# A three-layer graph network on one core: edge-search sums on TensorE, scatters of 128 rows, the first product in three parts

## Chip, cores and metric

The kernel runs on one core of a Trainium2 chip. The metric is the device time of one execution in microseconds.

## What is computed

There are 3125 nodes with 256 features and 53125 edges sorted by target, each node with a loop of its own. A row norm and relu stand before each of two networks, and each network's result is added to its input.

```python
h = x @ W_in + b_in                                   # first network
for l in range(3):
    msgs = edge_weight[:, None] * h[col]
    pooled = segment_sum(msgs, row) + h
    hid = relu(bn_train(pooled @ W1[l] + b1[l]))
    h = relu(bn_train(hid @ W2[l] + b2[l]))
...
e = relu(edge_attr @ ee_w1 + ee_b1) @ ee_w2 + ee_b2   # second network
agg = segment_sum(x[src] + e, dst)
h = (1.0 + eps) * x + agg                             # then three dense maps with layer norms
```

## The kernel before

The sparse sums are dense products. GpSimd scatters the weight of each edge, one element per row of a table, into a zeroed matrix A_d in memory (3200 x 3128 float32, ones on its diagonal), and the count of each edge into C_d. The product of a layer reads A_d in 25 blocks of 128 rows (`k`) and two groups of columns (`g`: 3 pieces of 512 columns, then 4 of about 398) through `ring`, five slots that SyncE fills; TensorE multiplies the block with `h_nm`.

Two edges between the same nodes must become one element. So VectorE searches: for each distance d from 1 to 39 it compares all keys with the keys d further on (`eqD`), sums the hits into `dupD`, multiplies them with the weights (`ewD`) and sums these into `totD`. `tbl` and `totD` are turned by TensorE (L1307) and copied to `idxA` and `wS`, one column for each of 425 scatters of 125 rows (`column`, L471). Ahead of it VectorE tests whether the edges are sorted and spread as the fast path needs (`dstQ`, `nxtQ`, `farQ`, flag `general`). The input's norm and its map (L1282 to L1291, the input stage) run on ScalarE and TensorE while VectorE searches.

In the edge stage (`edges`) 104 groups of 512 edges are mapped and summed: SyncE loads a chunk, TensorE turns it (L1325), ScalarE copies it to `aT` (L1074), and so on, with four chunk buffers. ScalarE also issues the fills there: `clear_rows` writes a block of A_d in three DMAs, `clear_counts` one of C_d, one block after each group. Scatters into A_d wait for the fills of the rows they can touch (semaphores fl0 to fl4, five blocks each); for number j that is `rows_of_scatter(j)`. SyncE loads block k of A_d when scatter `last_scatter(k)` has landed.

The first layer's product is cut at block `KA`, so that the early blocks can be summed while GpSimd still scatters for the later ones. Between the cut's halves TensorE turns the tables for C_d (`turn_tables(6, ...)`).

After the last layer, `turn_last` turns blocks of PT, VectorE adds them to x and takes row statistics (`add_rows`, `second_stats`, `second_scales`), ScalarE norms a row block to `h1t` and rounds it (`h1hi`), VectorE takes the low part (`h1lo`) and adds the turned block to S_T (`own_term`). Then follows the product with C_d (L1507), two matmuls for each piece.

## Time and profile before

| what | value |
| --- | --- |
| median of 3 runs | 2431.53 us (2429.82 to 2431.66) |
| the profiled execution's own time | 2429.92 us |
| its span | 2428.2 us |
| mean granted clock of TensorE | 0.964 |
| busy: TensorE, GpSimd, VectorE, ScalarE | 2094.2, 1041.4, 839.2, 579.0 us |
| HBM read and written | 187.32 MB, 83.70 MB |

The span reaches from the first to the last instruction of the profiled execution. Busy times of different engines overlap; a busy engine need not be the one that sets the end. PEld is the load of TensorE's weights, which runs beside its matmuls.

### The profile page before, as it was taken

To read this page: it belongs to the slowest core of one execution; us is meant where nothing else is said; L and a number is where in the kernel's file an instruction comes from. 1 tells how busy PE (TensorE), PEld (TensorE's weight loads), DVE (VectorE), ACT (ScalarE), POOL (GpSimd) and SP (SyncE) were. 2 spreads that over 40 slices of the span, in tenths; PEclk is the share of its full clock that TensorE was granted. 3 is DMA by queue.
4 is the path that set the end of the run, shared out by engine and by line. 5 is a ranking of instruction groups with operands and counts; after the bars stand their busy time and mean duration, and the time that the engine had idled before them with its cause. 6 is when DMAs were issued, how large, how long until landed. Compare 5 with 4: busy or idle time off the path is not lost.

```text
span 2428.2 us, 20128 instructions
## 1 busy us (share of the span) xinstructions
PE 2094.2 (86%) x6940; PEld 1198.6 (49%) x6940; DVE 839.2 (35%) x1599; ACT 579.0 (24%) x1078; POOL 1041.4 (43%) x865
## 2 busy tenths in 40 slices
PE   0495777888995999899998999995998989999995
PEld 0253454555442555344554445543787435456664
DVE  2695454566820002200003000027232134345554
ACT  0133232344200001400005000045101244334442
POOL 0005787888887737777777777200000000000000
PEclk9999998999997999999999999996899999999998
DMA  5205999422352544255551555402693000000000
GB/s 195 61 1 175 337 351 353 119 41 38 95 143 81 149 149 117 50 147 147 155 155 15 144 149 156 151 0 106 203 341 122 0 1 1 9 7 7 7 12 14
DMA packets 110201, 273.36 MB, mean 113 GB/s; under 512 B 47053, under 2 KB 74462, under 8 KB 104723
## 3 DMA queue, kind: packets, MB, share of 16 engines
q1 hardware_dynamic: 68786, 190.54, 24.2%
q10 hardware_dynamic: 14112, 80.08, 8.7%
q0 software_dynamic: 27200, 1.41, 3.4%
q8 instruction: 59, 0.97, 0.2%
q14 instruction: 44, 0.35, 0.0%
HBM read 187.32 MB, written 83.70 MB: 112 GB/s over the span
## 4 chain that ended last, share of the span: by engine, by line
PE 61%; POOL 18%; DVE 9%; issue 6%; SPq 3%; ACT 2%; DMA 1%; DVEq 0%; POOLq 0%
PE bank L1455 29%; POOL A_d L471 18%; PE bank L1540 14%; PE bank L1424 5%; PE bank L1507 5%; PE bank L1528 3%; PE bank L1561 3%; DVE eqD L606 1%; SPq L320 1%; DVE totD L611 1%; DVE ewD L624 1%; DVE dupD L618 1%; PE bank L1406 1%; SPq L332 1%; ACT PT L1135 1%
## 5 line engine op out<-in xcount | busy, mean ns | idle before, releaser
L1455 PE MATMUL bank<-ring,h_nm 128*128 128x512 f32 (+2 forms) x2100 | 805.1, 542 | 32.6 <-DMA ring<-A_d 29.7
L471 POOL DMA_INDIRECT A_d<-wS,idxA x425 | 533.4, 1255 | 325.7 <-DVE wS L648 196.5
L1455 PEld LDWEIGHTS bank<-ring,h_nm 128*128 128x128 f32 x2100 | 396.7, 191 | 406.6 <-issue 200.7
L471 POOL DMA_INDIRECT C_d<-cnt,idxC x425 | 504.4, 1187 | 166.5 <-issue 129.3
L1540 PE MATMUL bank<-za,w 128*128 128x512 f32 (+2 forms) x896 | 341.2, 543 | 12.2 <-ACT za L1221 12.2
L1540 PEld LDWEIGHTS bank<-za,w 128*128 128x128 f32 x896 | 171.2, 192 | 180.3 <-issue 133.5
L1352 PE MATMUL bank<-emb,hot 128*128 128x512 f32 x416 | 126.9, 428 | 30.9 <-issue 24.4
L796 DVE BATCH_NORM_STATS2 bst<-HT 128x6 f32<-128x512 f32 (+2 forms) x42 | 26.3, 626 | 329.0 <-ACT HT L1123 329.0
L1081 ACT ACTIVATE emb<-bank 128x512 fp32r<-128x512 f32 x208 | 113.1, 597 | 112.2 <-PE bank L1338 112.1
L666 DVE SCALAR_TENSOR_TENSOR emb<-bank,emb 128x512 fp32r<-128x512 f32 x208 | 133.3, 682 | 17.2 <-ACT emb L1081 17.2
L1160 ACT COPY PT<-bank 128x512 f32<-128x512 f32 (+2 forms) x28 | 14.9, 532 | 512.3 <-PE bank L1455 512.3
L1507 PE MATMUL bank<-ring,h1hi 128*128 128x398 f32 (+1 forms) x350 | 129.6, 370 | 4.0 <-DMA ring<-C_d 2.6
L1507 PE MATMUL bank<-ring,h1lo 128*128 128x398 f32 (+1 forms) x350 | 129.1, 369 | 0.0
L659 DVE TENSOR_TENSOR hot<-iota,relT 128x512 fp32r<-128x512 f32 x104 | 72.0, 693 | 162.2 <-PE bank L1352 128.2
L1338 PE MATMUL bank<-ee,aT 64*128 64x256 f32 x832 | 125.5, 423 | 0.0
L948 DVE TENSOR_TENSOR acc<-acc,sq 128x512 f32<-128x512 f32 (+2 forms) x84 | 52.4, 624 | 206.3 <-ACT sq L1205 206.3
L1352 PEld LDWEIGHTS bank<-emb,hot 128*128 128x128 f32 x416 | 72.5, 194 | 80.3 <-issue 70.3
L830 DVE COPY h_nm<-bank 128x256 f32<-128x256 f32 (+1 forms) x50 | 21.1, 423 | 235.4 <-PE bank L1406 235.4
L1561 PE MATMUL bank<-w,zb 128*128 128x256 f32 (+1 forms) x400 | 93.0, 393 | 8.9 <-DVE y L966 5.1
L1338 PEld LDWEIGHTS bank<-ee,aT 64*128 64x128 f32 x832 | 75.5, 196 | 45.4 <-issue 39.7
L1325 PE MATMUL bank<-ident,chunk 128*128 128x128 f32 x208 | 42.7, 288 | 59.5 <-DMA chunk<-in_edge_attr 31.6
L1561 PEld LDWEIGHTS bank<-w,zb 128*128 128x128 f32 (+1 forms) x400 | 77.5, 194 | 25.7 <-issue 8.5
(203 smaller groups left out, 1971.1 us busy)
## 6 DMA issues: line engine op xcount, KB each, us to landing
ring<-A_d SPq DMA_DIRECT2D x75, 795.0 KB, 4.4
ring<-A_d SPq DMA_DIRECT2D x75, 768.0 KB, 4.3
C_d<-zt ACTq DMA_DIRECT2D x25, 1564.0 KB, 34.4
ring<-C_d SPq DMA_DIRECT2D x25, 795.0 KB, 4.4
ring<-C_d SPq DMA_DIRECT2D x25, 768.0 KB, 4.3
chunk<-in_edge_attr SPq DMA_DIRECT2D x103, 128.0 KB, 3.0
A_d<-wS,idxA POOLq DMA_INDIRECT x425, 3.7
C_d<-cnt,idxC POOLq DMA_INDIRECT x425, 2.8
```

The source lines that it names most:

```text
L471: pool.indirect_dma_start(dram[:, :], bass.IndirectOffsetOnAxis(ap=idx[:, j:j + 1], axis=0), values[:, j:j + 1], None).then_inc(S[f"{name} ...
L659: dve.tensor_tensor(hot[:, slot, :, :], iota[:, :].unsqueeze(1).to_broadcast([P, GT, P]), relT[:, :, ds(g, 1)].to_broadcast([P, GT, P]), A ...
L666: dve.scalar_tensor_tensor(emb[:, slot, 2 * r:2 * r + 2, 1, :], bank[2 + 2 * slot + r][:, :].rearrange("p (j f) -> p j f", j=2), 0.0, emb[ ...
L1081: act.activation(emb[:, g % 2, 2 * r:2 * r + 2, 0, :], bank[2 + 2 * (g % 2) + r][:, :].rearrange("p (j f) -> p j f", j=2), ACT.Relu).then_ ...
L1338: ins = pe.matmul(pair[h][:, r * D:r * D + D], aT[h * EA:h * EA + EA, g % 2, r, :], ee1[h * EA:h * EA + EA, :], start=False, stop=r == 1)
L1352: ins = pe.matmul(bank[6 + u % 2][:, :], hot[:, g % 2, j, :], emb[:, g % 2, j % 2 * 2 + j // 2, :, :].rearrange("p h f -> p (h f)"), start ...
L1424: ins = pe.matmul(bank[o_ % 8][:, 0:n], w[:, l, kk, m * P:m * P + P], src[:, kk, c0:c0 + n], start=kk == 0, stop=kk == DH - 1)
L1455: ins = pe.matmul(bank[q][:, 0:w], h_nm[:, k, m * P:m * P + P], ring[:, n_ % NSLOT, at:at + w], start=opens, stop=closes)
L1507: ins = pe.matmul(bank[q][:, 0:w], part_[:, k, m * P:m * P + P], ring[:, n_ % NSLOT, at:at + w].bitcast(F32R), start=k == 0 and h == 0, st ...
L1528: ins = pe.matmul(bank[n_ % CB][:, 0:w], w1[:, kk, oc * P:oc * P + P], S_T[:, kk, c0:c0 + w], start=kk == 0, stop=kk == DH - 1)
L1540: ins = pe.matmul(bank[n_ % CB][:, 0:w], w2[:, kk, oc * P:oc * P + P], za[:, kk, 0:w], start=kk == 0, stop=kk == KH - 1)
L1561: ins = pe.matmul(bank[6 + b % 2][0:r, 0:D], zb[p % 2][:, kk, at:at + r], w3[:, kk, :], start=kk == 0, stop=kk == KH - 1)
```

## The change

The search's two sums move from VectorE to TensorE: each `eqD` and each `ewD` is multiplied with an identity matrix and summed in banks 0 and 1. Rows of the search have 512 edges instead of 500, and the tables 128 rows: 416 scatters instead of 425. The three parts of the flag's test (`check_order`, `windows`, `take_flag`) stand between the distances, behind number 6, 10 and 13, and use `dH` in place of three loads of their own. The search stands ahead of the input's statistics, norm and map; the edge loads come first on SyncE's and ScalarE's queues, each as one wide transfer and two short ones, and the first fills wait for them. Fills of A_d follow every third group of edges, those of C_d every second from group 60. The first product goes in three parts of the blocks: 0 to 12, 13 to 19 and 20 to 24, each with both column groups; a second set of additions into PT follows. Behind the last layer, the row norm runs `AHEAD` = 7 blocks in front of the product with C_d and beside it.

```diff
-RP = 125
-SC = E // RP
+RP = 128
+SC = -(-E // RP)
 RE = 4 * RP
 NR = -(-E // RE)
+RESTE = E - (NR - 1) * RE
...
+AHEAD = 7
+CLEAR_AT = 60
...
-        KA = 20
+        PARTS = ((0, 13), (13, 20), (20, NB))
         def stream(product):
             n_ = product * 2 * NB
-            for k0, k1 in ((0, KA), (KA, NB)) if product == 0 else ((0, NB),):
+            for k0, k1 in PARTS if product == 0 else ((0, NB),):
...
+        def load_edges(eng, src, dest):
+            wide = bass.AP(tensor=src.tensor, offset=src.offset + RE - SEG, ap=[[RE, NR - 2], [1, HW]])
+            eng.dma_start(dest[1:NR - 1, :], wide).then_inc(S["pair_in"], 16)
+            eng.dma_start(dest[0:1, SEG:HW], src[0:HW - SEG].rearrange("(a e) -> a e", a=1)
+                          ).then_inc(S["pair_in"], 16)
+            eng.dma_start(dest[NR - 1:NR, 0:SEG + RESTE], src[(NR - 1) * RE - SEG:E].rearrange("(a e) -> a e", a=1)
...
+            sp.wait_ge(S["q_clear"], 1)
+            load_edges(sp, t["dst"], dH)
+            sp.wait_ge(S["q_clear"], 3)
+            load_edges(sp, t["edge_weight"], wH)
+            sp.wait_ge(S["q_clear"], 4)
...
+            def check_order():
+                here = dH[:, SEG:SEG + RE]
+                c(dve.tensor_tensor(later[:, :], here, dH[:, SEG + 1:SEG + 1 + RE], ALU.is_gt))
+                c(dve.tensor_reduce(bad[0:NR, 0:1], later[:, :], AX.X, ALU.add))
+                c(dve.tensor_tensor(later[:, :], here, dH[:, 2 * SEG:2 * SEG + RE], ALU.is_equal))
+                c(dve.tensor_reduce(bad[0:NR, 1:2], later[:, :], AX.X, ALU.add))
+                c(dve.tensor_copy(dstF[:, :], here))
+                c(dve.tensor_scalar(dstF[:, :], dstF[:, :], float(N), None, ALU.min))
+                dve.sem_inc(S["q_ready"], 1)
...
+            def windows():
+                dve.wait_ge(S["first_done"], 1)
+                c(dve.tensor_scalar(first[:, :], bank[3][0:NGR, 0:1], float(WIN), None, ALU.min))
+                c(dve.tensor_scalar(relQ[:, :], dstF[:, :], first[:, 0:1], None, ALU.subtract))
...
+            def take_flag():
+                dve.wait_ge(S["q_turned"], 1)
+                c(dve.tensor_copy(relT[:, :, :], bank[4][:, 0:GT * NGR].rearrange("p (j g) -> p j g", j=GT)))
...
+            between = {6: check_order, 10: windows, 13: take_flag}
+            def compare(i):
+                if i >= 3:
+                    dve.wait_ge(S["dd"], steps["ew", i - 3])
+                    dve.wait_ge(S["pd"], 2 * i - 5)
+                d = near[i]
+                dve.tensor_tensor(eqD[:, i % 3, :], key[:, 0:HW - SEG], key[:, d:d + HW - SEG], ALU.is_equal
+                                  ).then_inc(S["dd"], 1)
+            compare(0)
+            for i, d in enumerate(near):
+                if i in between:
+                    between[i]()
+                if i < last:
+                    compare(i + 1)
+                dve.wait_ge(S["dd"], steps["eq", i])
+                if i >= 2:
+                    dve.wait_ge(S["pd"], 2 * i - 2)
+                dve.tensor_tensor(ewD[:, i % 2, :], eqD[:, i % 3, SEG:HW - SEG].bitcast(F32), wH[:, SEG + d:HW - SEG + d],
...
+            c(dve.tensor_scalar(later[:, :], bank[0][0:NR, 0:RE], 1.0, None, ALU.min))
+            c(dve.tensor_tensor(tbl[:, :], tbl[:, :], later[:, :], ALU.mult))
+            c(dve.tensor_tensor(tbl[:, :], tbl[:, :], key[:, inner], ALU.add))
+            dve.tensor_tensor(totD[:, :], totD[:, :], bank[1][0:NR, 0:RE], ALU.add).then_inc(S["dup_done"], 1)
+            def take_table(dest, src, name):
+                dve.tensor_copy(dest[:, :].rearrange("p (r q) -> p q r", q=4),
+                                src[0:RP, 0:SC].rearrange("p (q r) -> p q r", q=4)).then_inc(S[name], 1)
+            dve.wait_ge(S["turnA"], 1)
+            take_table(idxA, bank[4], "tabA")
+            take_table(wS, bank[5], "tabA")
...
-                    if isinstance(ps_, int) and g + FG < NB:
-                        clear_rows(g + FG)
-                    if isinstance(ps_, int) and NB <= g + FG < 2 * NB:
-                        clear_counts(g + FG - NB)
+                    if isinstance(ps_, int) and g % 3 == 0 and g // 3 + FG < NB:
+                        clear_rows(g // 3 + FG)
+                    if isinstance(ps_, int) and g >= CLEAR_AT and g % 2 == 0:
+                        clear_counts((g - CLEAR_AT) // 2)
+                if isinstance(ps_, int):
+                    for b in range((NGR - CLEAR_AT) // 2, NB):
...
+            def add_equal(i0, i1):
+                for i in range(i0, i1):
+                    pe.wait_ge(S["dd"], steps["eq", i])
+                    pe.matmul(bank[0][0:NR, 0:RE], identR[:, :],
+                              eqD[:, i % 3, SEG - near[i]:HW - SEG - near[i]], start=i == 0, stop=i == last
+                              ).then_inc(S["pd"], 1)
+                    pe.wait_ge(S["dd"], steps["ew", i])
+                    pe.matmul(bank[1][0:NR, 0:RE], ident[0:NR, 0:NR], ewD[:, i % 2, :], start=i == 0, stop=i == last
+                              ).then_inc(S["pd"], 1)
+            add_equal(0, 7)
...
-                    early = l == 0 and k < KA
-                    opens = k == 0 or l == 0 and k == KA
-                    closes = k == NB - 1 or l == 0 and k == KA - 1
-                    if l == 0 and g == 0 and k == KA:
-                        pe.wait_ge(S["early_ev"], OUTS)
+                    part_ = [p for p, (k0, k1) in enumerate(PARTS) if k0 <= k < k1][0] if l == 0 else len(PARTS) - 1
+                    opens = k == (PARTS[part_][0] if l == 0 else 0)
+                    closes = k == PARTS[part_][1] - 1
+                    mm = ("early_mm", "mid_mm", "agg_mm")[part_]
+                    base = OUTS * l
+                    if l == 0 and g == 0 and opens and part_:
+                        pe.wait_ge(S[("early_ev", "mid_ev")[part_ - 1]], OUTS)
...
+            pe.wait_ge(S["lin_ev"], OUTS * 2 * L)
+            pe.matmul(bank[2][:, 0:2 * KH], meanm[:, :], mb[:, :, :].rearrange("p a b -> p (a b)"), start=True, stop=True
+                      ).then_inc(S["b_sum"], 1)
+            for b in range(AHEAD + 2):
+                turn_block(L, b)
+            turn_rows(0)
+            pe.wait_ge(S["b_cen"], 2)
+            for n_, g, k in stream(L):
+                if g == 0 and k + AHEAD + 2 < NB:
+                    turn_block(L, k + AHEAD + 2)
+                add_counts(n_, g, k)
+                if g == 0 and k + 1 < NB:
+                    turn_rows(k + 1)
...
+            def add_part(mm, before, ev):
+                n_ = 0
+                for g in range(2):
+                    for m in range(DH):
+                        for i in (range(NG0), range(NG0, NPC))[g]:
+                            c0, w = PIECES[i]
+                            q = m * NG0 + i if g == 0 else m * (NPC - NG0) + i - NG0
+                            dve.wait_ge(S[before], n_ + 1)
+                            dve.wait_ge(S[mm], n_ + 1)
+                            dve.tensor_tensor(PT[:, m, c0:c0 + w], PT[:, m, c0:c0 + w], bank[q][:, 0:w], ALU.add
+                                              ).then_inc(S[ev], 1)
+                            n_ += 1
...
+            add_part("mid_mm", "early_ev", "mid_ev")
+            add_part("agg_mm", "mid_ev", "pool_ev")
...
+            for b in range(5):
+                add_rows(b)
+            second_stats(0)
+            for b in range(5, AHEAD):
+                add_rows(b)
             second_scales(0)
-            for g in range(5):
-                if g < 4:
-                    rows_in_five(g + 1)
-                for b in range(g * 5, g * 5 + 5):
-                    split_rows(b)
-                    if b:
-                        low_rows(b - 1)
-                        own_term(b - 1)
-                if g < 4:
-                    second_scales(g + 1)
+            for b in range(NB):
+                if b + AHEAD < NB:
+                    add_rows(b + AHEAD)
+                if (b + AHEAD) % 5 == 4 and b // 5 < 4:
+                    second_stats(b // 5 + 1)
+                split_rows(b)
```

**TensorE at the start of the program.** Before, its first rows are the flag's test (pairs, relQ, dstF, first, bad) and the input stage:

```order
L1268 MATMUL bank<-dstF,pairs 104x1
L1273 MATMUL bank<-ident,relQ 128x104 x4
L1273 MATMUL bank<-ident,dstF 128x104 x4
L1274 MATMUL bank<-ident,first 1x104
L1275 MATMUL bank<-bad,onesf 1x4
L1282 MATMUL bank<-ident,h_nm 128x128 x4
L1290 MATMUL bank<-W_in,hT 128x256 x2
```

In the changed kernel the sums of the search stand first, with the test's rows between them:

```order
L1259 MATMUL bank<-eqD,identR 104x512
L1263 MATMUL bank<-ewD,ident 104x512
L1259 MATMUL bank<-eqD,identR 104x512
L1263 MATMUL bank<-ewD,ident 104x512
L1268 MATMUL bank<-dstF,pairs 104x1
L1259 MATMUL bank<-eqD,identR 104x512
L1263 MATMUL bank<-ewD,ident 104x512
L1259 MATMUL bank<-eqD,identR 104x512
```

Of 39 pairs 7 stand ahead of the test's first row, 4 between it and the next and 28 behind; the input stage follows them and the turned tables.

**ScalarE in the edge stage**, where aT and emb are a group's copies and each trio of A_d rows a block's fill. Before:

```order
L1081 ACTIVATE emb<-bank 128x2x256 x2
L1026 DMA A_d<-ident 128x128
L1028 DMA A_d<-zt 128x640
L1030 DMA A_d<-zt 128x2360
L1074 COPY aT<-bank 128x256
L1081 ACTIVATE emb<-bank 128x2x256 x2
L1026 DMA A_d<-ident 128x128
L1028 DMA A_d<-zt 128x768
L1030 DMA A_d<-zt 128x2232
```

And changed:

```order
L1064 ACTIVATE emb<-bank 128x2x256 x2
L1006 DMA A_d<-ident 128x128
L1008 DMA A_d<-zt 128x640
L1010 DMA A_d<-zt 128x2360
L1057 COPY aT<-bank 128x256
L1064 ACTIVATE emb<-bank 128x2x256 x2
L1057 COPY aT<-bank 128x256
L1064 ACTIVATE emb<-bank 128x2x256 x2
L1057 COPY aT<-bank 128x256
L1064 ACTIVATE emb<-bank 128x2x256 x2
L1006 DMA A_d<-ident 128x128
```

Two groups without a fill now stand between two fills.

**TensorE behind the last layer**: PT is the layer's output being turned, h1t the normed block, ring the block of C_d. Before:

```order
L1406 MATMUL bank<-ident,PT 128x128 x20
L1478 MATMUL bank<-ident,h1t 128x128 x10
L1406 MATMUL bank<-ident,PT 128x128 x10
L1478 MATMUL bank<-ident,h1t 128x128 x10
L1406 MATMUL bank<-ident,PT 128x128 x10
L1478 MATMUL bank<-ident,h1t 128x128 x10
L1406 MATMUL bank<-ident,PT 128x128 x8
L1406 MATMUL bank<-ident,PT 53x128 x2
L1478 MATMUL bank<-ident,h1t 128x128 x20
L1489 MATMUL bank<-mb,meanm 128x16
L1507 MATMUL bank<-ring,h1hi 128x512
L1507 MATMUL bank<-ring,h1lo 128x512
```

And changed:

```order
L1508 MATMUL bank<-mb,meanm 128x16
L1411 MATMUL bank<-ident,PT 128x128 x18
L1479 MATMUL bank<-ident,h1t 128x128 x2
L1411 MATMUL bank<-ident,PT 128x128 x2
L1496 MATMUL bank<-ring,h1hi 128x512
L1496 MATMUL bank<-ring,h1lo 128x512
...
L1496 MATMUL bank<-ring,h1lo 128x512
L1479 MATMUL bank<-ident,h1t 128x128 x2
L1411 MATMUL bank<-ident,PT 128x128 x2
L1496 MATMUL bank<-ring,h1hi 128x512
```

All turns stood ahead of the first matmul with C_d; now 18 for PT and 2 for h1t do, and two of each stand between the blocks.

## Rows read from the trace of the kernel before

**Rows 1.** Page: busy time of the engines, share of the span, instructions.

```profile
PE 2094.2 (86%) x6940; PEld 1198.6 (49%) x6940; DVE 839.2 (35%) x1599; ACT 579.0 (24%) x1078; POOL 1041.4 (43%) x865
```

**Rows 2.** Chain that ended last, in order: start us, us, what.

```profile
776.17 4.90 DMA ring<-A_d
...
789.66 107.19 PE bank L1455 x320
...
951.75 21.23 PE bank L1424 x56
...
1012.97 5.15 PE bank L1455 x12
...
1651.60 9.21 ACT PT L1135 x14
...
1855.95 3.93 DVE S_T L919 x8
```

**Rows 3.** First 110 us in order of time, SyncE's queue, VectorE, TensorE.

```profile
19.70 15.15 SPq L320 DMA_DIRECT2D nxtQ<-in_dst  x1
...
79.17 0.28 DVE L554 CAST ee1b<-b_row 1x256 fp32r<-1x256 f32 x1 [20.33 <-DMA b_row<-in_L_gnn_ee_b]
...
84.93 8.26 DVE L575 BATCH_NORM_STATS2 st<-x_nm 128x6 f32<-128x256 f32 x25
...
97.90 1.09 PE L1282 MATMUL bank<-ident,h_nm 128*128 128x128 f32 x4 [11.61 <-ACT h_nm L1045]
```

**Rows 4.** 95 to 205 us by line and shape: count, busy, mean ns.

```profile
L1290 PE MATMUL bank<-W_in,hT 128*128 128x256 f32 x100 | 48.2, 637 | 0.1
L1290 PEld LDWEIGHTS bank<-W_in,hT 128*128 128x128 f32 x100 | 30.5, 335 | 5.6 <-issue 0.6 <-ACT hT L1056 0.5
```

**Rows 5.** Stretches: busy us by engine (instructions), clock, DMA share, GB/s.

```profile
97.50:185.50 88.00, 87.35 (x200) 49.76 (x200) 88.00 (x148) 28.18 (x75) 0.00 (x0) 1.00 0.02 7
1653.70:1708.60 54.90, 27.36 (x98) 15.59 (x97) 47.10 (x157) 30.14 (x67) 0.00 (x0) 0.53 0.27 96
1710.00:1715.00 5.00, 4.32 (x10) 3.47 (x11) 4.20 (x7) 0.00 (x0) 0.00 (x0) 0.50 0.00 0
1720.00:1730.00 10.00, 10.00 (x44) 8.10 (x44) 0.00 (x0) 0.00 (x0) 0.00 (x0) 1.00 0.84 293
1785.00:1856.00 71.00, 70.68 (x388) 70.66 (x389) 13.83 (x18) 0.00 (x0) 0.00 (x0) 1.00 0.77 273
```

**Rows 6.** Copies of the turned chunk (one per edge group), two stretches.

```profile
207.00:450.00 243.00, 20.11 (x54) 0.94 0.95 328
450.00:620.00 170.00, 18.65 (x50) 1.00 0.27 60
```

**Rows 7.** 196 to 208 us in order of time.

```profile
196.32 0.68 DVE L641 TENSOR_TENSOR tbl<-tbl,key 107x500 f32<-107x500 f32 x1
...
200.97 6.18 ACT L1067 ACTIVATE S_T<-zt,v_L_gnn_ee_b 128x3128 f32<-128x3128 f32 x4 [15.22 <-DVE wS L648]
...
205.83 0.66 PE L1325 MATMUL bank<-ident,chunk 128*128 128x128 f32 x2 [6.70 <-issue]
```

**Rows 8.** Line 471 in the first layer: ns min/median/max, first and last start.

```profile
L471 POOL DMA_INDIRECT A_d<-wS,idxA x424: 1182/1187/1705, 202.9 to 862.8; - x142
```

**Rows 9.** One matmul of the edge stage, TensorE in order of time.

```profile
211.35 1.20 PE L1334 MATMUL bank<-ee1b,two_rows 128*128 128x512 f32 x2
...
215.15 0.71 PE L1334 MATMUL bank<-ee1b,two_rows 128*128 128x512 f32 x2
```

**Rows 10.** Waits in order of total, 203 to 450 us: us, times, longest.

```profile
ACT aT L1074 <- issue: 56.7, 18, 4.9
...
PE bank L1325 <- DMA chunk<-in_edge_attr: 31.6, 22, 3.2
```

**Rows 11.** The same view, 640 to 1006 us.

```profile
PE bank L1455 <- DMA ring<-A_d: 29.7, 2, 18.5
```

**Rows 12.** 612 to 665 us, TensorE in order of time.

```profile
650.82 14.43 PE L1455 MATMUL bank<-ring,h_nm 128*128 128x512 f32 x33 [1.16 <-ACT S_T L1116]
```

More of the change, by code:

```diff
@@ L49 @@
 CLS = 8
-SPLIT = SEG
 DUMMY = NP * 3128
-assert RP * SC == E and (NR - 1) * RE + RP == E and DUMMY + E < 1 << 24
+PAD_DST = NP - 1
+PAD_SRC = NP
+assert 4 * NR == SC and DUMMY + RP * SC < 1 << 24
 KC = E // 25
@@ L80 @@
 NG2 = NGR // 2
-assert NGR == FULLG + 1 and NGR % 8 == 0
+assert NGR == FULLG + 1 and NGR % 8 == 0 and GE == RE
 WIN = NP - P
@@ L589, in _ @@
             dve.scalar_tensor_tensor(nb[:, :], mv[:, :, 0], -1.0, rs[:, :], ALU.mult, ALU.mult).then_inc(S["ln_nb"], 1)
-            near = range(1, SPLIT)
-            last = len(near) - 1
-            order = [("eq", 0)]
-            for i in range(len(near)):
-                order += [("eq", i + 1)] * (i < last) + [("dup", i)] + [("tot", i - 1)] * (i > 0) + [("ew", i)]
-            order.append(("tot", last))
-            at = {step: n + 1 for n, step in enumerate(order)}
-            def compare(i):
-                if i >= 3:
-                    dve.wait_ge(S["dd"], at["ew", i - 3])
-                d = near[i]
-                dve.tensor_tensor(eqD[:, i % 3, :], key[:, 0:HW - SEG], key[:, d:d + HW - SEG], ALU.is_equal
-                                  ).then_inc(S["dd"], 1)
@@ L833, in _ @@
             c(dve.tensor_scalar(eps2[:, :], epsv[:, :], 2.0, None, ALU.add))
+            dve.wait_ge(S["b_sum"], 1)
+            c(dve.tensor_reduce(mbs[:, :], bank[2][:, 0:2 * KH].rearrange("p (a b) -> p a b", a=2), AX.X, ALU.add))
+            for i in range(2):
+                dve.tensor_scalar(mb[:, i, :], mb[:, i, :], mbs[:, i:i + 1], None, ALU.subtract
+                                  ).then_inc(S["b_cen"], 1)
             dve.wait_ge(S["e2_ev"], OUTS)
@@ L1106, in _ @@
             with act.Else():
[L1107 removed]
+                act.wait_ge(S["tabA"], 2)
                 own_edges()
@@ L1184, in high_rows @@
                 act.copy(h1hi[:, b, :], t1t[:, b % 2, :]).then_inc(S["hi_done"], 1)
-            for g in range(5):
-                first_rows(g)
-                for b in range(g * 5, g * 5 + 5):
-                    norm_rows(b)
-                    if b:
-                        high_rows(b - 1)
-                if g == 4:
-                    high_rows(NB - 1)
+            first_rows(0)
+            for b in range(NB):
+                norm_rows(b)
+                if b:
+                    high_rows(b - 1)
+                if b % 5 == 3 and b // 5 < 4:
+                    first_rows(b // 5 + 1)
+            high_rows(NB - 1)
             def take_features(s, p, oc):
@@ L1274, in _, with turn_tables @@
             pe.matmul(bank[6][0:1, 0:NGR], first[:, 0:1], ident[0:NGR, 0:NGR], start=True, stop=True)
-            pe.matmul(bank[7][0:1, 0:4], onesf[0:NGR, 0:1], bad[:, :], start=True, stop=True).then_inc(S["q_turned"], 1)
+            pe.matmul(bank[7][0:1, 0:4], onesf[0:NR, 0:1], bad[0:NR, :], start=True, stop=True).then_inc(S["q_turned"], 1)
+            add_equal(11, last + 1)
+            def turn_tables(b_, places, values, name):
+                for i, src in enumerate((places, values)):
+                    for q in range(4):
+                        ins = pe.transpose(bank[b_ + i][0:RP, q * NR:(q + 1) * NR], src[:, q * RP:(q + 1) * RP],
+                                           ident[0:NR, 0:NR])
+                ins.then_inc(S[name], 1)
+            pe.wait_ge(S["flag_done"], 1)
+            pe.wait_ge(S["dup_done"], 1)
+            turn_tables(4, tbl, totD, "turnA")
             def turn_input(b):
@@ L1300, in _ @@
             pe.wait_ge(S["win_done"], NB)
-            pe.wait_ge(S["flag_done"], 1)
-            def turn_tables(b_, places, values, name):
-                for i, src in enumerate((places, values)):
-                    for q in range(4):
-                        ins = pe.transpose(bank[b_ + i][0:RP, q * NR:(q + 1) * NR], src[:, q * RP:(q + 1) * RP],
-                                           ident[0:NR, 0:NR])
-                ins.then_inc(S[name], 1)
-            pe.wait_ge(S["dup_done"], 1)
-            turn_tables(4, tbl, totD, "turnA")
-            pe.wait_ge(S["tabA"], 4)
+            pe.wait_ge(S["w_in"], 16 * (2 + 2 * L + 1))
+            pe.wait_ge(S["tabA"], 2)
             def edges(ps_):
```

320 lines of the change are left out of this document (108 added, 212 removed).

## The prediction

> **What bounds the kernel now.** I read the page first: TensorE is busy for 86% of the span [rows 1], so the question is what ends TensorE's waits in the other 14% and where it works at half speed. The chain that ended last [rows 2] shows four stretches. Up to about 200 us it is loads, then VectorE's search for repeated edges, then one turn of the tables. From there to 776 us it is GpSimd's scatters into A_d. From 789 to 1651 us and from 1856 us to the end it is TensorE, busy almost without a gap. Between 1651.60 and 1855.95 us lie the second row norm and the product with C_d.
>
> So four places can give time. (1) VectorE reaches its first real work late: a load on SyncE's queue took 15.15 us to issue, and a bias row ended another 20.33 us wait at 79.17 us [rows 3]. (2) In the edge stage VectorE, ScalarE and TensorE treat one group per pass; 54 groups took 243 us while the DMA engines were 95% busy, and 50 took 170 us at 27% [rows 6]. That is 4.5 us against 3.4 us a group. (3) The first layer's product waits 29.7 us for blocks of A_d whose scatters are not done [rows 11]. (4) In the 54.9 us from 1653.7 us VectorE is busy for 47.1 us, TensorE for 27.4 us at a granted clock of 0.53 [rows 5], and the product with C_d starts only behind it.
>
> **Search on TensorE.** Now VectorE runs four operations for each of 39 distances; 148 of them fill 88.0 us, 0.595 us each [rows 5]. Two of four go to TensorE. The other 78, 2.4% wider (512 instead of 500), take 78 x 0.61 = 47.6 us. The search now starts when dH, sH and wH have landed: nine transfers with nothing ahead of them, at about 12 us. Between the distances stand the three parts of the flag's test: 6, then 13, then 5 small operations, of which about 15 are full width at 0.5 to 0.7 us, and two waits for TensorE, 13.5 us in all.
>
> TensorE's share of a distance is one matmul of 512 columns in float32r and one in float32. The first has a pitch of 10.0 / 44 = 0.23 us, the second is two instructions at 5.15 / 12 = 0.43 us [rows 2, 5]: 1.09 us, less than VectorE's 1.22 us. That holds with a warm array. Cold, the same pair of 512-column matmuls took 1.20 us where it later took 0.71 us [rows 9], and by the doubled pitch a distance would cost 2.18 us on TensorE, with VectorE held to it, since eqD has three buffers and ewD two. TensorE stayed slow through the whole input stage (637 ns for 256 columns, 335 ns a weight load [rows 4]) although it was busy for 87.35 of 88 us [rows 5]; it became fast within 8 us of the edge stage [rows 7, 9]. The bounds for the search are thus 39 x 1.22 = 48 us and 39 x 2.18 = 85 us. The matmuls are dense and full width like those of the edge and product stages, so I take the low end, plus 9 us for four restarts (one at the start and one after each of three pauses, 2 to 3 distances each with 0.96 us more).
>
> The granted clock stood at 0.50 in the first 5 us of the product with C_d, behind a stretch of small transposes, and at 1.00 in the stretch 5 us on [rows 5]; that is the row nearest to such a pause. The Trainium skill, in TensorE: Matmul & The Clock Gate, section HAM oscillation, speaks against this change: bursts of matmuls with waits between them can fall back to the low clock in every pause. By that rule, with every distance cold, the sum below would be 28 us longer; it is the second case below.
>
> Sum for the tables: 12 + 47.6 + 13.5 + 9 = 82 us, 4 us for the last sums, then 5 us for turning and copying as now (196.32 to 200.97 us [rows 7]): 91 us instead of 201 us.
>
> **What is moved behind the search.** The input's row statistics and norm stood ahead of the search and its matmuls beside it: TensorE's input stage lasted 97.9 to 185.4 us, wholly under VectorE's 88 us. In the new order VectorE starts the statistics only behind the tables. From the first of them to TensorE's first transpose is 13.0 us [rows 3], less 1.7 us for copies that have gone elsewhere: TensorE starts at about 103 us, 5 us later than now. The same instructions in the same dependences then take 87.5 us again: 190.5 us. Then come the branch on the flag (TensorE's first chunk stands 4.9 us behind the finished tables; I take 3.8 us of it) and ScalarE's four fills of S_T, 6.2 us [rows 7]. First group of edges: about 200.5 us instead of 207 us. **Term 1: -6.5 us.** The 110 us by which the tables are early don't move TensorE by themselves; they move GpSimd.
>
> **Fills spread out.** ScalarE issued a block of A_d (three DMAs) in each of the first 20 groups and a block of C_d in each of the next 25. It sat 56.7 us in issuing, and TensorE waited 31.6 us for chunks behind those fills [rows 10]. Now it is a block of A_d in every third group and one of C_d in every second from group 60. A block of 128 x 3128 x 4 bytes, 1.60 MB, at 328 GB/s is 4.9 us of DMA time; over 10.2 us and 6.8 us that is 0.48 and 0.72 of the engines, on top of 0.27 [rows 6]: room in the first, just full in the second. With room, every group goes at 3.4 us: 104 x 3.4 = 354 us instead of 413 us, 59 us less. Bounds: nothing gained (the fills only move) and 59 us; with four chunk buffers 13.6 us deep against bursts of 4.9 us I take all but 5 us. **Term 2: -54 us.** TensorE reaches the first product at 200.5 + 354 + 5 + 31 (last group and second edge map, 620 to 650.82 us [rows 6, 12]) = 590 us.
>
> **Scatters and the three parts.** 425 scatters started 1.56 us apart (659.9 us for 424 [rows 8]); now 416. They begin at 91 us, but number 69 needs A_d's blocks 5 to 9, filled in groups 0, 3, ... 12: 200.5 + 41 + 10 (landing) = 252 us. Unhindered it would be at 91 + 108 = 199 us, so GpSimd waits about 53 us. The next limits (number 154 at 385 us, blocks filled by 302 us) don't bind. The last of 347 remaining is out at 252 + 541 = 793 us, landed by 798 us. TensorE needs it for block 23 of the first column group of the third part: 590 + 20 x 10.74 + 3 x 5.37 = 821 us, at 5.37 us a block. It is there 23 us early, and the second part needs scatter 355 at 770 us, where it is out by 700 us. So the 29.7 us wait goes. Against that a third part adds 14 evictions on VectorE, hidden but at the hand-over of banks: I take five of 0.49 us (8 such additions took 3.93 us [rows 2]), 2.5 us, between none and 14. The tables for C_d are turned before the second part, at 732 us; the scatters into C_d start at about 795 us instead of 888 us and end near 1445 us, ahead of the product. **Term 3: -27 us**, the middle layers unchanged.
>
> **Second norm under the product with C_d.** Before: 1651.60 to 1855.95 us, 204.4 us [rows 2]. After: ScalarE's application 9.2 us [rows 2], then its square root, scales, one norm, split and low part, about 5 us: the first matmul at +14 us instead of +59. Each of 25 blocks of the first column group costs 12 x 0.23 = 2.8 us plus four transposes of about 0.2 us, 3.6 us; VectorE needs 47.1 / 25 = 1.9 us [rows 5], so TensorE sets the pace and VectorE's work is covered. 14 + 90 + 4 (VectorE centres w1 and frees the banks, about 5 us mostly exposed) + 70.6 (second group [rows 5]) = 178.6 us. **Term 4: -26 us.** If VectorE fell behind, 3.6 us would grow; it has 1.7 us to spare.
>
> **Sum.** 2429.9 - 6.5 - 54 - 27 - 26 = 2316.4 us against the profiled execution. Its time lies 1.6 us below the median of the runs, so 2318 us.
>
> **Rivals.**
> 1. *TensorE sets the search.* Every distance cold: +37 us less the 9 us already counted, +28 us, all of it on the path, since the norm follows the tables: 2346 us. For it speaks the slow input stage [rows 4]; against it that the edge stage warmed at once. Chance 0.17.
> 2. *The input stage comes out warm*, because a dense search stands ahead of it. Its 3.5 us a block would be about 2.1 us, -35 us; the scatters then wait less too (last one landed at 763 us against a need at 786): 2283 us. Against it: 11 us without matmuls lie between. Chance 0.12.
> 3. *The fills still collide.* The chunk loads and ring loads wait for blocks of C_d at a DMA share near 1, or GpSimd's long wait at scatter 69 grows. Half of term 2 lost: 2345 us. Chance 0.13.
> 4. *Slower than before.* The one mechanism is a scatter of 128 rows whose pitch is well over that of 125 rows. The last one must land by 821 us; with 347 behind the wait at 252 us, the pitch may rise to 1.62 us at no cost. Each 0.1 us above costs 35 us in the first layer, and from 1.74 us on the 416 scatters into C_d hold the product with C_d too. At 2.0 us the layer ends 132 us late and C_d 100 us later still: about 2500 us. It decides from 1.9 us. Minimum and median 1182 and 1187 ns [rows 8] for 125 rows speak for a fixed cost. Chance 0.02.
> 5. *Nothing moves*, because the product waits for A_d for another reason: the 29.7 us stay and GpSimd's wait eats the rest; only term 4 acts, 2405 us. Chance 0.02.
>
> **Chances and range.** The forecast itself (2300 to 2335 us) has 0.54. Rivals 1 and 3 lie at 2345 to 2346 us, so the upper end is 2352 us; rival 2 lies at 2283 us, so the lower end is 2278 us. That leaves out the slower cases and mixtures, about 0.2 in all. Faster by over 0.2% (what a measurement of this kernel can tell from no change): 0.97; within: 0.01; slower: 0.02.
>
> **What the profile after would show.** The first scatter near 91 us, one gap of about 50 us at scatter 69, the last near 793 us; in the search TensorE's pairs at 1.2 us a distance (right) or 2.2 us (rival 1); 3.4 us a group through the edge stage; no wait for the ring's A_d blocks; the first matmul with C_d 14 us behind the last norm. The prediction falls if the tables come after 125 us, if a group takes over 4 us, or if the ring of A_d again heads TensorE's waits.

## The result, and the profile after

The changed kernel took 2272.69 us in the median of four runs: 2253.00, 2292.47, 2252.82 and 2292.39. The kernel before took 2430.70 us beside it. The ratio of the lower two runs to the runs of before is 0.927, interval 0.925 to 0.929. No run took 2272 us: this kernel has two times, 39.5 us apart, and the median of four fell between them. The first experiment shows where in the kernel they part. The execution profiled here took 2253.0 us (span 2251.2), 176.9 us less than the profiled one of before.

The page of the kernel after, busy time of each engine:

```profile
PE 2078.1 (92%) x7057; PEld 1189.2 (53%) x7057; DVE 802.9 (36%) x1525; ACT 580.4 (26%) x1078; POOL 815.2 (36%) x845
```

TensorE's share rose from 86% [rows 1] to 92%: with about the same busy time, it is waits that went. Of the chain of work that ended last, these pieces answer to [rows 2]:

```profile
541.29 67.23 PE bank L1461 x156
608.82 69.76 PE bank L1461 x208
...
680.09 36.09 PE bank L1461 x84
...
754.96 26.00 PE bank L1461 x60
...
808.37 11.88 PE bank L1429 x28
...
1508.73 6.46 ACT PT L1122 x9
...
1522.70 5.46 PE bank L1496 x12
1528.60 2.80 PE bank L1496 x12
1531.83 2.80 PE bank L1496 x12
...
1601.33 2.20 DVE w1s L890
...
1605.92 72.32 PE bank L1496 x386
1678.26 3.93 DVE S_T L901 x8
```

The first product (line 1461) runs without a wait for the ring, where 29.7 us of waits stood before [rows 11]. The product with C_d (line 1496) starts 14.0 us behind ScalarE's last application (1508.73 to 1522.70 us).

The search, and the input stage's first blocks, in order of time:

```profile
10.60 0.78 DVE L526 SCALAR_TENSOR_TENSOR key<-dH,sH 104x592 f32<-104x592 int32 x1 [0.85 <-DMA wH<-in_edge_weight]
...
84.85 0.88 DVE L610 COPY wS<-bank 128x416 f32<-128x416 f32 x1
...
98.04 1.09 PE L1296 MATMUL bank<-ident,h_nm 128*128 128x128 f32 x4 [13.96 <-ACT h_nm L1028]
99.22 2.07 PE L1304 MATMUL bank<-W_in,hT 128*128 128x256 f32 x4
...
102.12 1.03 PE L1304 MATMUL bank<-W_in,hT 128*128 128x256 f32 x4
```

The tables are done at 85.7 us. TensorE, which turned them, stands still for 13.96 us up to 98.04 us, starts the input stage slow (2.07 us for the four products of line 1304) and doubles its speed with the next block (1.03 us). The stage by line and shape, with its clock in the stretch view, answers to [rows 4, 5]:

```profile
L1304 PE MATMUL bank<-W_in,hT 128*128 128x256 f32 x100 | 26.9, 393 | 0.1
...
98.00:152.00 54.00, 48.77 (x202) 29.63 (x202) 0.00 (x0) 30.18 (x75) 40.89 (x44) 0.94 0.02 2
```

393 ns in place of 637 ns. The edge stage's copies (one per group) and the scatters of both kernels, each by its line with ns min/median/max, first and last start; first those of the kernel before, whose row for the copies was not shown:

```profile
L1074 ACT COPY aT<-bank x104: 350/373/376, 207.1 to 618.7; 128x256 f32<-128x256 f32 x104
```

and of the kernel after:

```profile
L1057 ACT COPY aT<-bank x104: 345/373/374, 155.8 to 509.2; 128x256 f32<-128x256 f32 x104
...
L462 POOL DMA_INDIRECT A_d<-wS,idxA x416: 954/958/1485, 86.0 to 657.8; - x139
```

The edges start 51.3 us earlier and their copies span 353.4 us in place of 411.6. A scatter of 128 rows takes 0.958 us where one of 125 took 1.187 us [rows 8]; the last starts at 657.8 us, 205 us earlier.

By the prediction's terms, from these rows and [rows 2]:

| | forecast | measured | from |
|---|---|---|---|
| Term 1, start of the edges | -6.5 | -51.3 | 207.1 to 155.8 |
| Term 2, copies of the edge stage | -54 | -58.2 | 411.6 to 353.4 |
| Term 3, first product | -27 | -33.8 | 650.82..951.75 to 541.29..808.37 |
| Term 4, second norm and product with C_d | -26 | -34.8 | 204.35 to 169.53 |
| all else | 0 | +1.2 | the rest of -176.9 |

### The profile page after: what moved, and what is told of

Same layout as the page of the kernel before. It is cut to its first block, busy times and chain, and to the rows that moved or that the text cites. A ratio compares the mean times of both kernels' runs of the same rounds, so it can differ in the third digit from the quotient of the medians.

```text
span 2251.2 us, 20350 instructions
## 1 busy us (share of the span) xinstructions
PE 2078.1 (92%) x7057; PEld 1189.2 (53%) x7057; DVE 802.9 (36%) x1525; ACT 580.4 (26%) x1078; POOL 815.2 (36%) x845
## 3 DMA queue, kind: packets, MB, share of 16 engines
q0 software_dynamic: 26624, 0.48, 0.9%
## 4 chain that ended last, share of the span: by engine, by line
PE 86%; DVE 7%; issue 3%; ACT 2%; DVEq 1%; DMA 0%; SPq 0%; ACTq 0%
PE bank L1461 35%; PE bank L1543 15%; PE bank L1496 6%; PE bank L1429 6%; PE bank L1355 5%; PE bank L1531 4%; PE bank L1564 3%; PE bank L1341 3%; DVE emb L641 2%; PE bank L1263 2%; PE bank L1337 1%; PE bank L1304 1%; PE bank L1395 1%; PE bank L1411 1%; PE bank L1305 1%
## 5 line engine op out<-in xcount | busy, mean ns | idle before, releaser
L462 POOL DMA_INDIRECT A_d<-wS,idxA x416 | 414.3, 996 | 240.7 <-issue 125.0
L462 POOL DMA_INDIRECT C_d<-cnt,idxC x416 | 398.3, 957 | 150.3 <-issue 126.6
L1355 PE MATMUL bank<-emb,hot 128*128 128x512 f32 x416 | 121.9, 415 | 41.2 <-issue 31.0
L1341 PE MATMUL bank<-ee,aT 64*128 64x256 f32 x832 | 120.6, 409 | 0.0
L1531 PE MATMUL bank<-S_T,w 128*128 128x512 f32 (+2 forms) x224 | 85.1, 538 | 1.6 <-DVE S_T L901 1.6
```

The source lines that it names most:

```text
L462: pool.indirect_dma_start(dram[:, :], bass.IndirectOffsetOnAxis(ap=idx[:, j:j + 1], axis=0), values[:, j:j + 1], None).then_inc(S[f"{name} ...
L1341: ins = pe.matmul(pair[h][:, r * D:r * D + D], aT[h * EA:h * EA + EA, g % 2, r, :], ee1[h * EA:h * EA + EA, :], start=False, stop=r == 1)
L1355: ins = pe.matmul(bank[6 + u % 2][:, :], hot[:, g % 2, j, :], emb[:, g % 2, j % 2 * 2 + j // 2, :, :].rearrange("p h f -> p (h f)"), start ...
L1531: ins = pe.matmul(bank[n_ % CB][:, 0:w], w1[:, kk, oc * P:oc * P + P], S_T[:, kk, c0:c0 + w], start=kk == 0, stop=kk == DH - 1)
```

## The experiments

Each time is a median; ratios are to the kernel before, run on the same chip, with 95% intervals.

**1. The kernel after, unchanged, once more.** 

> The changed kernel again, nothing edited. Theory A (the array's clock in the input stage decides between two times of one program): the runs fall on two values, about 2253 and 2292 us, with a mean granted clock of about 0.969 and 0.952, and nothing between; the profile with the short time shows the input stage at 1.9 us a block. Rival B (the spread is in the transfers of the edge stage): times spread between the two values, and the granted clock does not go with them.

Seven runs: five between 2251.9 and 2255.4 us, two at 2292.0 and 2293.0. The profiled execution was one of the long ones. Its input stage:

```profile
98.35 1.09 PE L1296 MATMUL bank<-ident,h_nm 128*128 128x128 f32 x4 [13.96 <-ACT h_nm L1028]
99.53 2.07 PE L1304 MATMUL bank<-W_in,hT 128*128 128x256 f32 x4
...
103.17 1.91 PE L1304 MATMUL bank<-W_in,hT 128*128 128x256 f32 x4
...
L1304 PE MATMUL bank<-W_in,hT 128*128 128x256 f32 x100 | 48.2, 637 | 0.1
...
98.00:185.00 87.00, 86.56 (x199) 49.69 (x200) 0.00 (x0) 27.98 (x74) 57.38 (x60) 0.50 0.02 1
...
L1057 ACT COPY aT<-bank x104: 349/373/374, 195.4 to 548.5; 128x256 f32<-128x256 f32 x104
```

The wait ahead (13.96 us) and the first block are alike in both executions; here the second block stays slow and the clock is 0.50 (1.2 GHz) to the end. Edges start at 195.4 us in place of 155.8: 39.6 us, the whole distance between the two times. From there on the two traces agree (copies over 353.1 and 353.4 us). So in this stage the forecast's main line (87.5 us) and its rival 2 (the stage at the high clock) both come true, and the same program takes either.

**2. Dense products ahead of the input stage.**

```diff
             turn_tables(4, tbl, totD, "turnA")
+            for _ in range(14):
+                pe.matmul(bank[6][:, :], ident[:, :], zt[:, 0:512], start=True, stop=True)
```

> 14 matmuls of 512 columns of zeros stand between the turned tables and the input stage, where TensorE is idle for 14 us; their sums are never read. Theory A: the array is fast when the input stage begins, all runs lie at 2249 to 2254 us and none at 2292. Rival B: as many long runs as without them. Rival C (the clock does not count matmuls of zeros, or the stage itself lets it fall): still two values.

2252.55 us, five runs between 2251.4 and 2256.8. None is at 2292. Six kernels below have the same lines (experiments 3, 4 and 6): in none of them do two of its runs, 25 in all, lie more than 8.1 us apart, and in the profiled execution of each of the seven a product of line 1304's kind takes 382 ns. The trace, stretch of the input stage:

```profile
98.00:146.00 48.00, 46.67 (x199) 28.67 (x200) 0.21 (x2) 28.22 (x74) 36.41 (x39) 1.00 0.02 2
```

Clock 1.00 from the first block. It gains nothing over the shorter time; it makes that time the only one seen.

**3. The fills.** One block per group again, with the dense products (first kernel), and the reverse: the kernel before with the spread fills only.

```diff
-                    if isinstance(ps_, int) and g % 3 == 0 and g // 3 + FG < NB:
-                        clear_rows(g // 3 + FG)
-                    if isinstance(ps_, int) and g >= CLEAR_AT and g % 2 == 0:
-                        clear_counts((g - CLEAR_AT) // 2)
...
+                    if isinstance(ps_, int) and g + FG < NB:
+                        clear_rows(g + FG)
+                    if isinstance(ps_, int) and NB <= g + FG < 2 * NB:
+                        clear_counts(g + FG - NB)
```

> As the one with the 14 matmuls, and the fills go back to one block behind every group. Theory (spreading the fills is worth 54 to 61 us): the edge stage takes 413 us again, GpSimd's wait at scatter 69 falls away, time 2305 to 2315 us. Rival (the fills only move, and the edge stage would be as fast beside the early scatters): under 2270 us.

2283.07 us: 30.5 us slower than with the fills spread, half of what I had expected. The copies span 382 us, neither 353 nor 412.

> The kernel before with only the fills spread out. Theory (the edge stage gets 55 to 60 us shorter, but the first product then waits for scatters that began at 201 us): the time falls by 0 to 30 us only, and the ring of A_d holds TensorE for 60 us or more. Rival (the fills' 60 us are free whatever else is done): 2370 us.

2440.26 us, ratio 1.0045 (1.0029 to 1.0062): spreading the fills makes the old kernel 10 us slower. Yet it did what it should. The copies, the scatters, the product's waits (us, times, longest), then TensorE in the first product, in order of time:

```profile
L1074 ACT COPY aT<-bank x104: 372/373/374, 207.2 to 566.5; 128x256 f32<-128x256 f32 x104
...
L471 POOL DMA_INDIRECT A_d<-wS,idxA x425: 1182/1187/1682, 200.9 to 870.1; - x142
...
PE bank L1458 <- DMA ring<-A_d: 81.5, 5, 19.3
...
683.69 6.81 PE L1458 MATMUL bank<-ring,h_nm 128*128 128x512 f32 x12 [7.59 <-DMA ring<-A_d]
709.77 7.43 PE L1458 MATMUL bank<-ring,h_nm 128*128 128x512 f32 x12 [19.26 <-DMA ring<-A_d]
735.48 8.22 PE L1458 MATMUL bank<-ring,h_nm 128*128 128x512 f32 x12 [18.28 <-DMA ring<-A_d]
```

The copies end 52.2 us earlier, and the product then waits 81.5 us in five waits for A_d, where it waited 29.7 [rows 11]. The last scatter sets the end, and it starts at 870.1 us in place of 862.8, since the mean of a scatter is 1.274 us in place of 1.255. That this is so because fills now run beside the scatters for longer is argued, not shown. In the old kernel the fills hid behind GpSimd.

**4. What else is in the edge stage's gain: the rows of a scatter.** First the price by rows, in a single execution (the four quarters of both scatter series with 128, 125, 120 and 112 rows):

```diff
-                pool.indirect_dma_start(dram[:, :], bass.IndirectOffsetOnAxis(ap=idx[:, j:j + 1], axis=0),
-                                        values[:, j:j + 1], None).then_inc(S[f"{name}{j % CLS}"], 16)
+                r = (128, 125, 120, 112)[j // 104] if SCATTER is None else SCATTER
+                pool.indirect_dma_start(dram[:, :], bass.IndirectOffsetOnAxis(ap=idx[0:r, j:j + 1], axis=0),
+                                        values[0:r, j:j + 1], None).then_inc(S[f"{name}{j % CLS}"], 16)
```

> The changed kernel, where scatters 0 to 103 write all 128 rows of their table's column, 104 to 207 only 125, 208 to 311 only 120 and 312 to 415 only 112; the edges of the other rows are left out. Theory (the pitch depends on a row count that 16 divides): about 1.27 us for 128 and 112, 1.5 us for 125, between them for 120. Rival (the fixed part fell for another reason, such as the neighbouring transfers): 1.27 us for all four.

GpSimd in order of time, in the undisturbed series into C_d, a pair from each quarter:

```profile
759.70 0.96 POOL L464 DMA_INDIRECT C_d<-cnt,idxC  x1 [0.31 <-issue]
760.96 0.96 POOL L464 DMA_INDIRECT C_d<-cnt,idxC  x1 [0.30 <-issue]
...
899.72 1.18 POOL L464 DMA_INDIRECT C_d<-cnt,idxC  x1 [0.30 <-issue]
901.21 1.18 POOL L464 DMA_INDIRECT C_d<-cnt,idxC  x1 [0.30 <-issue]
...
1060.14 0.99 POOL L464 DMA_INDIRECT C_d<-cnt,idxC  x1 [0.30 <-issue]
1061.43 0.98 POOL L464 DMA_INDIRECT C_d<-cnt,idxC  x1 [0.31 <-issue]
...
1199.65 0.93 POOL L464 DMA_INDIRECT C_d<-cnt,idxC  x1 [0.30 <-issue]
1200.89 0.93 POOL L464 DMA_INDIRECT C_d<-cnt,idxC  x1 [0.30 <-issue]
```

0.96 us for 128 rows, 1.18 for 125, 0.98 for 120, 0.93 for 112. Only 125 stands out, so it is not a price per row, nor a fixed one. (This execution took 2295.96 us: its input stage stood at the low clock.) Then 125 rows in all scatters (`idx[0:125, ...]`, `values[0:125, ...]`), with the fills spread and with them dense:

> As the run with 14 dense products ahead of the input stage (2252.55 us), but each scatter takes 125 of its 128 rows; the edges of the last three rows are left out of the counts. Theory (rows decide the price of a scatter, and that price is GpSimd's and the DMA queues' alone while its scatters keep ahead of the product): duration 1.18 us in place of 0.96, pitch 1.49 to 1.6 in place of 1.26 to 1.32, last A_d scatter at 770 to 785 us in place of 656; the copies aT span some 359 us, as in the kernel before with spread fills, in place of 352.8; the last part of the first product waits up to 15 us for rows of A_d; 2258 to 2275 us. Rival (a scatter's price follows from which kernel it stands in, not from its rows): duration stays 0.96 and the time stays at 2250 to 2255.

> As the run with dense products and fills one block per group (2283.07 us, copies aT over 382 us), but each scatter takes 125 of its 128 rows; the edges of the last three rows are left out of the counts. Theory (scatters of 125 rows and the dense fills hinder one another on the DMA engines: this is the part of the edge stage's gain that spreading alone doesn't explain): the copies aT span 405 to 415 us, near the 411.6 of the kernel before, and the whole takes 2305 to 2320 us. Rival (the other 29 us come from something else in the change): the copies stay at 380 to 386 us, and the whole at 2283 to 2292 us.

2257.59 us and 2317.36 us, at the edges of what the theory had. With the fills spread the last scatter into A_d starts at 751.5 us, earlier than the 770 to 785 expected, and the product doesn't wait for it. The four combinations, all from about the same start of the edges:

| copies aT, first to last | fills spread | fills dense |
|---|---|---|
| scatters of 128 rows | 352.8 us (2252.55) | 382.2 us (2283.07) |
| scatters of 125 rows | 354.4 us (2257.59) | 416.0 us (2317.36) |

With the fills dense the DMA engines are the limit, and there the rows of a scatter are worth 34 us; with the fills spread they are worth 1.6 us there and 5 us in the whole. The stretch views, first dense with 125 rows, then dense with 128:

```profile
260.00:360.00 100.00, 72.78 (x360) 45.35 (x362) 50.90 (x87) 30.64 (x63) 79.97 (x66) 0.93 1.00 350
```

```profile
260.00:360.00 100.00, 77.18 (x417) 48.40 (x414) 56.53 (x97) 35.01 (x72) 76.30 (x78) 0.99 1.00 393
```

Both have a DMA share of 1.00, but 350 GB/s against 393 (last column). The page's line of the scatters' queue says where the rest goes; before, then after:

```profile
q0 software_dynamic: 27200, 1.41, 3.4%
```

```profile
q0 software_dynamic: 26624, 0.48, 0.9%
```

About the same packets, a third of the bytes, a quarter of the time of the 16 engines. In the run with 125 rows and spread fills 26624 packets moved 1.38 MB at 3.5%, so it is the rows. Why the scatter with fewer rows moves more bytes, no view shows. The Trainium skill, in DMA: Bandwidth & Descriptors, section Why a DMA increments its semaphore by 16 and not by 1, says that a transfer is dealt to the largest number of engines up to 16 that divides the outer dimension on both of its sides, apart from some direct copies that GpSimd issues: by that 16 for 128 and 112 rows, 15 for 120 and 5 for 125. The order of the four durations agrees with it; over how many engines a scatter here is spread, no view of this case shows.

**5. The last phase alone, on the kernel before** (the second norm's rows, its statistics and the centring of w1's biases moved as in the change; nothing else; the main loop of the diff):

```diff
-            for g in range(5):
-                if g < 4:
-                    rows_in_five(g + 1)
-                for b in range(g * 5, g * 5 + 5):
-                    split_rows(b)
...
+            for b in range(NB):
+                if b + AHEAD < NB:
+                    add_rows(b + AHEAD)
```

> The kernel before with only the last part of the change: the row norm beside the product with C_d. Theory (the four places add up): the 204.4 us from the last norm of the layers to the end of the product with C_d become 169.5 us, and the time is 2395 to 2397 us. Rival (part of this gain comes from the rest of the change): 2400 us or more.

2394.91 us, ratio 0.9855 (0.9839 to 0.9872): 34.8 us less, as in the table of terms. Term 4 stands by itself.

**6. ScalarE's fills of S_T, and the third part.** In the kernel after, the four fills of S_T (line 1050, 6.19 us) lie between the input stage and the edges. The next kernel has the dense products and moves the fills right behind the tables:

```diff
+            act.wait_ge(S["tabA"], 2)
+            own_edges()
             act.wait_ge(S["ln_var"], 2 * NB)
...
-                act.wait_ge(S["tabA"], 2)
-                own_edges()
                 edges(0)
```

> As the one with the 14 matmuls, and ScalarE's four fills of S_T stand right behind the tables, ahead of the row norm, where ScalarE waits for VectorE's statistics. Theory (the fills of S_T stand bare on the path between the input stage and the edges): 5 to 6 us less, 2244 to 2248 us. Rival (the branch and the first chunk set the start of the edges): 0 to 2 us less.

2248.68 us, ratio 0.9251 (0.9239 to 0.9263), 3.9 us less than with the dense products alone, where I had expected 5 to 6. ScalarE, in order of time:

```profile
84.80 6.19 ACT L1028 ACTIVATE S_T<-zt,v_L_gnn_ee_b 128x3128 f32<-128x3128 f32 x4 [27.06 <-DVE wS L610]
...
150.19 0.37 ACT L1060 COPY aT<-bank 128x256 f32<-128x256 f32 x1 [5.34 <-PE bank L1331]
```

The fills now lie in the wait for the row variances; the first group's copy is at 150.2 us in place of 155.9.

Two parts of the first product (blocks 0 to 19 and 20 to 24) in place of three, first with the dense products alone, then with the fills of S_T moved as well:

```diff
-        PARTS = ((0, 13), (13, 20), (20, NB))
+        PARTS = ((0, 20), (20, NB))
```

The second set of additions into PT and its semaphores go with it.

> As the one with the 14 matmuls, and the first product in two parts again, blocks 0 to 19 and 20 to 24. Theory (the third part is worth nothing once the scatters run ahead): the time changes by -3 to +1 us. Rival (the third part saves a wait for scatters or for the tables of C_d): 10 us or more slower.

> The best kernel so far (dense products ahead of the input stage, ScalarE's own-edge rows moved ahead of the row norm; 2248.68 us) with the first product in two parts (blocks 0 to 19, 20 to 24) in place of three. Theory (the third part is worth nothing, since scatters of 128 rows end at 650 us, 100 us ahead of the last part): 2245 to 2250 us. Rival (with the product starting 6 us earlier the second limit bites): over 2253 us.

2251.69 us against 2252.55, and 2246.10 us (ratio 0.9243, 0.9227 to 0.9258) against 2248.68. The ranges overlap, so no worth of the third part is seen; the last scatter starts some 100 us before the product's last part. The last kernel is the fastest of the study; its gain over its neighbour is not shown.

**7. The kernel before with dense products ahead of its input stage.**

```diff
             pe.wait_ge(S["w_in"], 16 * (4 + 2 * L + 1))
+            pe.wait_ge(S["s_init"], 1)
+            pe.wait_ge(S["ln_var"], NB)
+            for _ in range(20):
+                pe.matmul(bank[2][:, :], ident[:, :], zt[:, 0:512], start=True, stop=True)
```

> The kernel before with 20 dense products of zeros on TensorE between the row variances and the input stage. Theory (in the kernel before, the input stage's clock is hidden, since the search's tables come after it): the input stage's blocks take under 1.4 us in place of 2.6 or more, the stage ends some 30 to 45 us earlier, and the edges still start at 200 to 208 us; time within 0.3% of 2430. Rival (the stage's end sets the start of the edges there as well): 2385 to 2400 us. Second rival (the burst does not hold the clock there, since VectorE works on the search at the same time and starves the stage): blocks stay at 3 us and the time at 2430.

2432.38 us, ratio 1.0006 (0.9996 to 1.0016), no change. Its trace, by line and shape, then ScalarE in order of time:

```profile
L1290 PE MATMUL bank<-W_in,hT 128*128 128x256 f32 x100 | 25.9, 382 | 0.3 <-ACT hT L1056 0.3
...
159.07 0.37 ACT L1060 COPY h_nm<-bank 128x256 f32<-128x256 f32 x1 [1.31 <-PE bank L1291]
200.48 6.18 ACT L1067 ACTIVATE S_T<-zt,v_L_gnn_ee_b 128x3128 f32<-128x3128 f32 x4 [41.03 <-DVE wS L648]
```

The stage ends 26 us earlier (I had expected 30 to 45) and ScalarE waits 41.03 us for the tables: the clock of this stage was hidden in the old kernel, and the change uncovered it. The second rival fell too: VectorE is busy for all of the 28 us from 130 to 158 us, and the products beside it still take 382 ns.

## Why the prediction was wrong, and what of it held

**The step that failed** is in term 1: "The same instructions in the same dependences then take 87.5 us again: 190.5 us." They take 48 us in seven of the eleven runs of the unchanged kernel and 87 in the other four, by the two traces and the times of the rest. I had the shorter stage as rival 2 with a chance of 0.12, and put against it that "11 us without matmuls lie between". There are 13.96 us without matmuls in both traces, and the stage sped up behind them in one and not in the other; so such a gap does not decide it. Two things are to be learned from the step. The duration of the old stage was read as the stage's own, where it was one setting of a clock. And in the old kernel the other setting was worth nothing, since the tables came later in any case (experiment 7); when the change took the search away from beside the stage, its cover went, and the stage's length became the start of the edges. In the three profiled executions of the old order (the kernel before, experiments 3 and 5) a product of this stage took 637 or 638 ns.

**The terms that were too small** are the other half of the miss. With the stage as long as I had it, the kernel takes 2292 us and not 2318: term 1 was 5 us short in its start, term 2 4 us, term 3 7 us and term 4 9 us. The high level of the clock takes off another 39.6 us, to 2253. My range reached down to 2278 us, for rival 2 at 2283, but no rival held both its gain and larger other terms; that is where the shorter runs lie, and either part alone would have left the time inside the range (2292 and 2278 us).

**Term 1 otherwise.** The longer execution (experiment 1) starts the edges at 195.4 us, 11.7 us earlier instead of 6.5: tables at about 86 us, not 91, and TensorE's stage at 98.3 us, not 103. Rival 1 fell: in the search VectorE's products wait for TensorE 3.3 us in all, in seven waits, not 9 and not 37. TensorE is slow in the first matmuls behind a start and a pause. First the wait (us, times, longest), then TensorE in order of time behind the first pause, of 3.85 us up to 26.96 us (the granted clock is 0.51 from 26 to 32 us):

```profile
DVE ewD L594 <- PE bank L1263: 3.3, 7, 0.8
...
30.49 1.42 PE L1259 MATMUL bank<-eqD,identR 104*104 104x512 f32 x1
...
33.89 0.79 PE L1259 MATMUL bank<-eqD,identR 104*104 104x512 f32 x1
```

The Trainium skill, in TensorE: Matmul & The Clock Gate, section HAM oscillation, warns that bursts between waits can fall back to the low clock. These rows agree that it happens; its price here was 3.3 us.

**Term 2** was right in its mechanism and its size, -58.2 for -54: 3.4 us a group. But the gain belongs to a pair of edits, the spread fills and the early scatters: spread fills alone brought nothing in the kernel before (experiment 3). And of the 63 us between the far corners of the table in experiment 4 spreading alone gives 62 and the scatters' rows alone 34: both relieve the same DMA engines, so the two gains overlap. The forecast had the scatters' DMA time nowhere.

**Term 3** was 6.8 us too small. The waits went as forecast, 29.7 us. I had missed what the waits do to the clock behind them; in the kernel before, TensorE in order of time:

```profile
755.00 7.65 PE L1455 MATMUL bank<-ring,h_nm 128*128 128x512 f32 x12 [11.21 <-DMA ring<-A_d]
781.11 8.24 PE L1455 MATMUL bank<-ring,h_nm 128*128 128x512 f32 x12 [18.46 <-DMA ring<-A_d]
```

Twelve such matmuls take 5.15 us otherwise [rows 2]: 5.6 us lost behind the two waits. With the 29.7 us that makes 35.3; the 1.5 us by which the term is less is put down to the hand-overs of banks, forecast at 2.5, but wasn't measured by itself. The scatters started 1.26 to 1.32 us apart, not 1.56, and GpSimd waited 32.2 us for the fills, not 53; the last was out at 658 us, not 793. None of this shortens the product. Rival 4 (a dearer scatter) had the sign of the surprise reversed.

**Term 4**: 14.0 us to the first matmul as forecast; 25 blocks took 78.6 us, not 90, since a block with its four transposes costs 3.2 and later 3.0 us in place of 3.6; centring 4.6 us for 4; the second group 72.3 us for 70.6. Sum 169.5 for 178.6.

Not settled: what decides, from run to run and behind the same 13.96 us pause, which level TensorE's clock takes in the input stage. That dense products ahead of it fix the level is shown (30 runs without a long one, against 4 long ones in 11, and a fifth in experiment 4's first kernel); whether fewer than 14 would do wasn't tried. No run takes the search's sums or its place by themselves: terms 1 and 3 are read from the traces of the whole change, and only term 4 was run alone with its gain. That each scatter's cost follows from the number of engines it is dealt to is argued from the rule and four sizes, not shown.

## What to carry to other kernels

Before you move work out from beside a stage, ask what that stage's own length is at either level of TensorE's clock: a stage of small transposes and short matmuls that was hidden becomes the path, and then its level is worth nearly half its length (39.6 of 87 us here). Dense matmuls ahead of it, in time when TensorE waits anyway, held the level at no cost here. An edit that frees DMA or an engine can be worth nothing until another moves the next limit; test it alone as well, for alone it may cost. Give an indirect scatter 128 rows, padded if need be: 112 and 120 were about as cheap, 125 was not.

## What the runs showed of the hardware

- A scatter of 128 rows costs less than one of 125: 0.96 against 1.18 us on GpSimd, 0.9% against 3.4% of the DMA engines' time. I had thought the cost fixed.
- One program, on the same chip, ran a stage of 25 blocks at 1.9 us or at 3.5 us a block, and the choice held to the end of the stage.
- The clock column can be wrong about such a stage: it says 1.00 for the input stage before [rows 5], where the products took 637 ns [rows 4], and 0.50 for the same 637 ns in experiment 1. For experiment 7's products of 382 ns it says 1.00 again. The mean duration of one matmul of known shape is the surer sign.
